# A DLRM tower with a CIN layer: diagonal blocks through DRAM, embT in runs of eight, 24 later one-hot pieces

## The chip, the core and the metric

One core of one Trainium2 chip. The time is the device time of one execution in microseconds (us), median of the runs shown. Engines are named as in the profile: PE (TensorE matmul), PEld (its weight load), DVE (VectorE), ACT (ScalarE), POOL (GpSimd), SP (SyncE, here only a DMA queue).

## The reference, cut to what matters

512 samples, 39 fields, 16 numbers per field. Ten tables have 1000 rows, eight have 1250, the other 21 have 12500 or 125000.

```python
e = stack([tbl_f[ids[:, f]] for f in range(39)], axis=1)      # 512 x 39 x 16
x = e; outs = []
for W in (W0, W1):                                            # 128 x (last*39)
    inter = (x[:, :, None, :] * e[:, None, :, :]).reshape(B, last * 39, 16)
    x = einsum('bid,hi->bhd', inter, W)
    outs.append(x.sum(axis=-1))
h = concatenate(outs + [dense_ctx], axis=1)                   # 512 x 272
h = relu(h @ W_top1 + b_top1); h = relu(h @ W_top2 + b_top2)
y = h @ W_top3
```

## The kernel before, in words

The batch is cut into four tiles of 128 samples (TILES), a tile into four columns (COLS) of 32 samples by 16 dims, that is 512 numbers a row. All float32 matmuls of size are done in pieces: a value is split into a high part (rounded, written by ACT) and the rest (by DVE), and two or three matmuls add up.

**Getting e.** `look_up` on POOL (L350) gathers one field of one tile by one indirect DMA: 21 for tile 0 and 35 for each later tile, 126 in all, in order. The other fields come from small tables in SBUF by one-hot matmuls: `small_first` (tile 0, 18 fields) and `small_later` (tiles 1 to 3, the first LATE = 4 fields, 12 pieces). A piece is: `spread` (PE copies the ids over 125 partitions), a comparison by DVE (`equal`, `hot_first`, `hot_later`) that leaves a one-hot matrix, `find_a` or `find_b` (PE, one-hot times table), then `pick` and `gather` on DVE (a masked product and a sum that pick one row of eight or sixteen). This stage, the prologue, ends when `split_emb` (ACT L657, DVE L827) has written the high and low parts of tile 0 into emb_split.

**A tile.** `transpose_emb` (PE L386) turns emb_split in four quarters of four dims, `take_embT` copies each quarter from PSUM into embT, whose columns are ordered (sample, dim). Then steps n, four to a column (three wide ones and one narrow one): `partners` (PE L427, L430) picks partner fields into sel_ps, `multiply` (DVE L853) multiplies by base_sb, `products_hi` (ACT) and `products_lo` (DVE) split the product, `main` (PE L446 to L450) adds it into x1_ps. `base_rows` (PE L394) and `take_base` (ACT) fetch the base fields of the next column. The steps of one tile run on into the next: its last five slots are steps -5 to -1 of the next tile, and `split_emb` of the next tile stands at step -5, its transposes at -4.

**Layer two.** x1 is transposed (`transpose_x1`, L410) and split; `gram` (PE L468 to L470) multiplies it with e_diag, a block diagonal matrix that holds e for eight samples at a time, and gives 320 columns per group of eight samples; `take_gram` (ACT) stores them, `layer2` (L478) multiplies by W1. The blocks of e_diag are made so: `emb_rows` (PE L400, four transposes a column) turns embT back, `take_emb_rows` (ACT) copies that to e_rows, and `diagonals` on SP (L332) issues eight DMAs a column, from e_rows in SBUF to e_diag in SBUF, 128 in all. t_ps, one PSUM bank, is shared in a fixed order (`t_uses`, waited on by `t_turn` and counted by t_free) by a quarter of the transposed embeddings, the base rows, the transposed x1 and emb_rows.

**What sets the order.** Every engine's list is written out by hand in `do_tile` of that engine; semaphores with constant counts join them. Constants come in one after another on SP's queue before the first `diagonals`; ACT and DVE wait for all six of consts_in, then split the dense features in the prologue (`dense3_r`, `wt1d3_r`).

Of the kernel before, what the change touches and what calls it, by code (L numbers as in the profile page):

```python
# [13 lines left out]
P = 128  # L14
# [6 lines left out]
GF = F + 1  # L21
# [4 lines left out]
SPLIT = 2 * F  # L26
# [11 lines left out]
LATE = 4  # L38
# [8 lines left out]
ROWS_IN_B = 80  # L47

# [36 lines left out]
def t_uses(first):  # L85


    uses = [("emb", 0), ("base", 0)] if first else [("tr", -1), ("emb", 0), ("base", 0), ("xT", -2)]
    for c in range(COLS - 1):
        uses += [("base", c + 1)] + ([] if first and c == 0 else [("xT", c - 1)]) + [("tr", c)]  # L90
    return uses


T_FIRST, T_LATER, T_END = t_uses(True), t_uses(False), [("tr", -1), ("xT", -2), ("xT", -1)]
# [16 lines left out]
def t_count(tile, use):  # L111

    if tile == 0:
        return T_FIRST.index(use) + 1
    before = (tile - 1) * len(T_LATER) + len(T_FIRST)
    if use == ("tr", -2):
        return before
    uses = T_END if tile == TILES else T_LATER
    return before + uses.index(use) + 1
# [7 lines left out]
def looked_up_fields(tile, p):  # L127

    first, end = part(p)
    return range(max(first, SMALL if tile == 0 else LATE), end)  # L130


def build(nc, ids, keys, tables_a, tables_b, marks, dense3, sel, ident, ones_col, w0a, w0b, w1, wt1, wt1d3, wt2, wt3, b1, b2, tables, out):
    ctx = ExitStack()
    with ctx:
# [14 lines left out]
        sel_r = sb("sel_r", [SPLIT, (CHUNKS + 2) * P], F32R)  # L150
# [11 lines left out]
        e_rows = sb("e_rows", [P, 2, NG, SPLIT])  # L162
        e_diag = [sb(f"e_diag{i}", [P, NG, 2, GB, GF], F32R) for i in range(COLS)]
        ones_sb = sb("ones_sb", [P, GB])
# [12 lines left out]
        y_sb = e_rows[0:1, :, :, :].rearrange("p c n f -> p (c n f)")[:, 0:B]  # L177

        marks_sb = sb("marks_sb", [P, 2 + SPAN_B])
        keys_sb = x1_sb[0:KEY_ROWS, 0, :].bitcast(I32)  # L180
        keys_r = embT[0:KEY_ROWS, 0:B // D, :].rearrange("p b d -> p (b d)")
        rows_r = embT[0:KEY_ROWS, B // D:B // D + 3, :].rearrange("p b d -> p (b d)")
# [3 lines left out]
        gram_flat = gram_sb[:, :, :].rearrange("p j b -> p (j b)")  # L186
        small_a = gram_flat[:, 0:NA * WA]
# [5 lines left out]
        mask_l = masks[:, 256:256 + (TILES - 1) * LATE * SPAN_A].rearrange("p (t f a) -> p t f a", f=LATE, a=SPAN_A)  # L193
        x1T_lo_flat = x1T_lo[0:KEYS_A, :, :, :].rearrange("p c n h -> p (c n h)")
        prod_lo_flat = prod_lo[:, :, :, :].rearrange("p s a n -> p (s a n)")
        hot_a = x1T_lo_flat[:, 0:NA * P]
        hot_b = prod_lo_flat[0:KEYS_B, 0:NB * P]
        end_a, end_b = NA * P, NB * P
        hot_l = [x1T_lo_flat[:, end_a:end_a + 2 * (B - P)].rearrange("k (f b) -> k f b", f=2),
                 prod_lo_flat[0:KEYS_A, end_b:end_b + 2 * (B - P)].rearrange("k (f b) -> k f b", f=2)]  # L200
# [3 lines left out]
        sel_sb = prod[0:SPLIT, 2, :, :].rearrange("p a n -> p (a n)")  # L204
        dense3_sb, wt1d3_sb = prod[0:LROWS, LAST, 0, :], prod[0:LROWS, LAST, 1, :]
# [6 lines left out]
        def four_of_e(x):  # L212
# [4 lines left out]
        h1_lo = e_diag[0][:, :, :, :, :].rearrange("p n s b f -> p (n s b f)")[:, 0:4 * E].rearrange(  # L217
            "p (k n) -> p k n", n=E)
# [23 lines left out]
        consts_in = sem("consts_in")  # L242
        w1_in = sem("w1_in")
# [8 lines left out]
        hot_done = sem("hot_done")  # L252
        found_done = sem("found_done")
# [7 lines left out]
        diag_ready = sem("diag_ready")  # L261
        emb_hi_done = sem("emb_hi_done")
        emb_lo_done = sem("emb_lo_done")
        emb_turned = sem("emb_turned")
# [37 lines left out]
        def _(sp):  # L302
# [7 lines left out]
            sp.dma_start(sel_sb, sel).then_inc(consts_in, 16)  # L310
            sp.dma_start(w0a_sb, w0a).then_inc(consts_in, 16)
            sp.dma_start(w0b_sb, w0b).then_inc(consts_in, 16)
            sp.dma_start(ones_sb[:, :], ones_col).then_inc(consts_in, 16)
            sp.dma_start(dense3_sb, dense3).then_inc(consts_in, 16)
            sp.dma_start(wt1d3_sb, wt1d3).then_inc(consts_in, 16)
            sp.dma_start(w1_sb[:, :, :], w1).then_inc(w1_in, 16)
            sp.dma_start(wt1_sb[:, :, :], wt1[0:2 * P, :].rearrange("(k p) n -> p k n", p=P)).then_inc(tower_in, 16)
# [4 lines left out]
            sp.wait_ge(diag_ready, COLS)  # L322
# [12 lines left out]

            for t in range(TILES + 1):
# [793 lines left out]
```

## Time and profile before

| | us |
|---|---|
| median of 3 runs | 267.53 (267.12 to 269.32) |
| the profiled execution, its own time | 269.44 |
| its span in the trace | 267.6 |
| POOL busy | 137.2 (51%), 126 gathers |
| PE / DVE / ACT busy | 228.8 / 181.8 / 165.8 |

The span is what the trace covers, the time is what the device took for the launch; 1.8 us lie around the span. PEclk is the clock that TensorE was granted, as a share of 2.4 GHz (5 means 1.2 GHz).

### The profile page before, as it was taken

To read this page: it belongs to the slowest core of one execution; us is meant where nothing else is said; L and a number is where in the kernel's file an instruction comes from. 1 tells how busy PE (TensorE), PEld (TensorE's weight loads), DVE (VectorE), ACT (ScalarE), POOL (GpSimd) and SP (SyncE) were. 2 spreads that over 40 slices of the span, in tenths; PEclk is the share of its full clock that TensorE was granted. 3 is DMA by queue.
4 is the path that set the end of the run, shared out by engine and by line. 5 is a ranking of instruction groups with operands and counts; after the bars stand their busy time and mean duration, and the time that the engine had idled before them with its cause. 6 is when DMAs were issued, how large, how long until landed. Compare 5 with 4: busy or idle time off the path is not lost.

```text
span 267.6 us, 3691 instructions
## 1 busy us (share of the span) xinstructions
PE 228.8 (85%) x1306; PEld 196.1 (73%) x1306; DVE 181.8 (68%) x225; ACT 165.8 (62%) x260; POOL 137.2 (51%) x130
## 2 busy tenths in 40 slices
PE   1873457977948999999899999998999999879996
PEld 1853444755736788998777889876788998669994
DVE  3499958689824989767769985776988659552200
ACT  6922034564638889426998963389898157799122
POOL 4778778787777887787778778750000000000000
PEclk9996756899995999999999999999999999999999
DMA  6996000021121001111220021212001010210000
GB/s 185 272 369 210 6 10 7 5 30 19 21 31 23 12 5 21 18 18 19 28 35 9 8 29 11 27 15 32 8 0 23 4 25 0 33 19 0 2 0 0
DMA packets 25713, 10.63 MB, mean 40 GB/s; under 512 B 21880, under 2 KB 24536, under 8 KB 25487
## 3 DMA queue, kind: packets, MB, share of 16 engines
q1 hardware_dynamic: 21663, 9.36, 14.4%
q0 software_dynamic: 4032, 1.04, 4.3%
q8 instruction: 10, 0.16, 0.3%
q14 instruction: 8, 0.07, 0.1%
HBM read 7.82 MB, written 0.00 MB: 29 GB/s over the span
## 4 chain that ended last, share of the span: by engine, by line
POOL 51%; PE 23%; issue 15%; ACT 7%; DMA 2%; DVE 1%; POOLq 0%; ACTq 0%
POOL emb L350 51%; PE gz_ps L478 7%; ACT gram_sb L657 3%; PE x_ps L446 2%; PE x_ps L447 2%; PE x_ps L448 2%; PE sel_ps L427 1%; ACT prod_hi L657 1%; PE gz_ps L468 1%; ACT embT L657 1%; PE gz_ps L470 1%; PE gz_ps L469 1%; DMA emb<-tbl_dram,ids_sb 1%; DMA ids_sb<-ids_dram 1%; PE sel_ps L641 1%
## 5 line engine op out<-in xcount | busy, mean ns | idle before, releaser
L350 POOL DMA_INDIRECT emb<-tbl_dram,ids_sb x126 | 137.0, 1088 | 40.9 <-issue 38.1
L827 DVE TENSOR_TENSOR prod_lo<-prod,prod_hi 128x1024 fp32r<-128x1024 f32 x48 | 58.6, 1221 | 24.0 <-ACT prod_hi L657 23.6
L657 ACT ACTIVATE prod_hi<-prod 128x1024 fp32r<-128x1024 f32 x64 | 60.4, 946 | 17.4 <-DVE prod L853 16.6
L853 DVE TENSOR_TENSOR prod<-sel_ps,base_sb 128x1024 f32<-128x1024 f32 x48 | 58.4, 1219 | 9.8 <-PE sel_ps L427 7.6
L446 PE MATMUL x_ps<-prod_hi,w_hi 128*128 128x512 f32 x96 | 40.2, 419 | 5.0 <-DVE prod_lo L827 3.4
L657 ACT ACTIVATE gram_sb<-gz_ps 128x320 f32<-128x320 f32 x64 | 42.5, 772 | 2.6 <-PE gz_ps L470 2.6
L478 PEld LDWEIGHTS gz_ps<-gram_sb,w_sb 128*128 128x128 f32 x312 | 37.1, 192 | 2.7 <-ACT gram_sb L657 1.7
L447 PE MATMUL x_ps<-prod_lo,w_hi 128*128 128x512 f32 x96 | 38.8, 404 | 0.0
L448 PE MATMUL x_ps<-prod_hi,w_lo 128*128 128x512 f32 x96 | 38.3, 399 | 0.0
L478 PE MATMUL gz_ps<-gram_sb,w_sb 128*128 128x128 f32 x312 | 37.7, 276 | 0.5 <-ACT gram_sb L657 0.5
L427 PE MATMUL sel_ps<-embT,sel_r 78*128 78x512 f32 x96 | 33.2, 430 | 2.2 <-ACT embT L657 1.1
L446 PEld LDWEIGHTS x_ps<-prod_hi,w_hi 128*128 128x128 f32 x96 | 18.7, 195 | 12.0 <-ACT x_sb L657 4.0
L657 ACT ACTIVATE base_sb<-t_ps 128x512 f32<-128x512 f32 x16 | 9.6, 598 | 20.1 <-PE t_ps L394 20.1
L448 PEld LDWEIGHTS x_ps<-prod_hi,w_lo 128*128 128x128 f32 x96 | 18.7, 195 | 4.4
L447 PEld LDWEIGHTS x_ps<-prod_lo,w_hi 128*128 128x128 f32 x96 | 18.8, 196 | 3.6
L468 PE MATMUL gz_ps<-e_diag,x1T_hi 128*128 128x320 f32 x64 | 20.2, 316 | 1.4 <-DVE x1T_lo L827 1.4
L469 PE MATMUL gz_ps<-e_diag,x1T_hi 128*128 128x320 f32 x64 | 19.8, 309 | 0.0
L470 PE MATMUL gz_ps<-e_diag,x1T_lo 128*128 128x320 f32 x64 | 19.7, 308 | 0.0
L427 PEld LDWEIGHTS sel_ps<-embT,sel_r 78*128 78x128 f32 x96 | 15.7, 193 | 4.4 <-issue 2.0
L386 PE MATMUL gz_ps<-ident_sb,emb_split 128*78 128x128 f32 x44 | 8.4, 345 | 11.7 <-DVE emb_split L827 11.2
L386 PEld LDWEIGHTS gz_ps<-ident_sb,emb_split 128*78 128x78 f32 x44 | 6.0, 163 | 13.2 <-DVE emb_split L827 6.5
L827 DVE TENSOR_TENSOR x1T_lo<-t_ps,x1T_hi 128x512 fp32r<-128x512 f32 x16 | 11.0, 689 | 6.5 <-ACT x1T_hi L657 6.3
(120 smaller groups left out, 313.8 us busy)
## 6 DMA issues: line engine op xcount, KB each, us to landing
w_sb<-w_dram SPq DMA_DIRECT2D x1, 2496.0 KB, 15.9
e_diag<-e_rows SPq DMA_DIRECT2D x128, 19.5 KB
emb<-tbl_dram,ids_sb POOLq DMA_INDIRECT x126, 2.4
wt_sb<-wt_dram SPq DMA_DIRECT2D x2, 512.0 KB, 16.7
gram_sb<-tables_a_dram SPq DMA_DIRECT2D x1, 640.0 KB, 4.7
gram_sb<-tables_b_dram SPq DMA_DIRECT2D x1, 640.0 KB, 7.1
prod<-w0a_dram SPq DMA_DIRECT2D x1, 448.0 KB
prod<-w0b_dram SPq DMA_DIRECT2D x1, 448.0 KB
```

Source lines behind the costliest of these rows:

```text
L350: pool.indirect_dma_start(emb[:, tile, f * D:(f + 1) * D], None, tables[f], bass.IndirectOffsetOnAxis(ap=ids_sb[:, tile * F + f:tile * F + ...
L427: mm = nc.tensor.matmul(sel_ps[s % 2][:, a, :], selector(1 + 2 * s + a), column(c), start=True, stop=True)
L446: nc.tensor.matmul(x1_ps[:, :], w0_hi[:, k, :], hi, start=(k == 0), stop=False)
L447: nc.tensor.matmul(x1_ps[:, :], w0_hi[:, k, :], lo, start=False, stop=False)
L448: mm = nc.tensor.matmul(x1_ps[:, :], w0_lo[:, k, :], hi, start=False, stop=False)
L468: nc.tensor.matmul(o, x1T_hi[:, c % COLS, g, :], e_hi, start=True, stop=False)
L469: nc.tensor.matmul(o, x1T_hi[:, c % COLS, g, :], e_lo, start=False, stop=False)
L470: nc.tensor.matmul(o, x1T_lo[:, c % COLS, g, :], e_hi, start=False, stop=True).then_inc(g_done, 1)
L478: mm = nc.tensor.matmul(z_ps[:, 0:P], w1_sb[:, j, :], gram_sb[:, j, :], start=(j == 0), stop=(j == F - 1))
L657: return nc.scalar.activation(o, i, ACT.Copy)
L827: return nc.vector.tensor_tensor(o, whole, hi, ALU.subtract)
L853: nc.vector.tensor_tensor(prod[:, s, :, :], sel_ps[s % 2][:, :, :], base, ALU.mult).then_inc(mult_done, 1)
```

## The change

Three parts. (1) The diagonal blocks no longer come from embT: after `split_emb` of a tile SP writes emb_split to a DRAM tensor by 16 DMAs, waits for them, and reads the blocks into e_diag by 32 DMAs. `emb_rows`, `take_emb_rows` and their turns of t_ps go. emb_split is laid out (dim, part and field) and carries a column of ones and one of zeros, so the ones that DVE wrote into e_diag go too. (2) embT is laid out (group of eight samples, dim, sample), so that a copy out of PSUM writes runs of eight numbers. (3) LATE becomes 18, 10, 10 and 4 fields for tiles 0 to 3: 24 pieces instead of 12, in three batches of eight, whose comparison is done by ACT as relu(1 - |x|); POOL issues 114 gathers. Beside these: the dense features are loaded later and split within tile 0, at steps 4 and 5; sel_r is copied by ACT; e_diag is zeroed by 4 instead of 16 instructions; `keep_busy` adds three matmuls whose result nobody reads.

```diff
-LATE = 4
+LATE = [SMALL, NA, NA, 4]
+LATER = [(t, f) for t in range(1, TILES) for f in range(LATE[t])]
+BATCH = 8
...
-        emb_split = sb("emb_split", [P, SPLIT, D])
-        embT = sb("embT", [SPLIT, P, D], F32R)
+        emb_split = sb("emb_split", [P, D, 2 * GF])
+        embT = sb("embT", [SPLIT, COLS * NG, D, GB], F32R)
...
             def diagonals(tile):
-                for c in range(-1 if tile > 0 else 0, 0 if tile == TILES else COLS - 1):
-                    sp.wait_ge(t_free, t_count(tile, ("tr", c)))
-                    for g in range(GB):
-                        rows = slice(g * D, (g + 1) * D)
-                        sp.dma_start(e_diag[c % COLS][rows, :, :, g, 0:F].bitcast(F32),
-                                     e_rows[rows, c % 2, :, :].rearrange("p n (s f) -> p n s f", s=2),
-                                     ).then_inc(diag_in[c % COLS], 16)
+                sp.wait_ge(emb_lo_done, count(tile, PARTS, PARTS))
+                for c in range(COLS):
+                    for g in range(NG):
+                        to = bass.AP(e_dram, ((tile * COLS + c) * GB * D * NG + g) * 2 * GF,
+                                     [[D * NG * 2 * GF, GB], [NG * 2 * GF, D], [1, 2 * GF]])
+                        sp.dma_start(to, emb_split[slice(c * CB + g * GB, c * CB + (g + 1) * GB), :, :]
+                                     ).then_inc(emb_stored, 16)
+                sp.wait_ge(emb_stored, 16 * COLS * NG * (tile + 1))
+                if tile == 0:
+                    sp.wait_ge(diag_zero, COLS)
+                for c in range(COLS):
+                    if tile > 0:
+                        sp.wait_ge(g_done, count(tile, SLOTS, NG * (c - COLS + 1)))
+                    for k in range(GB):
+                        sp.dma_start(e_diag[c][slice(k, P, GB), k, :, :].bitcast(F32),
+                                     e_dram[tile, c, k, :, :, :]).then_inc(diag_in[c], 16)
...
-                    copy(emb_split[:, first:end, :].bitcast(F32R),
-                         emb[:, tile, first * D:end * D].rearrange("p (f d) -> p f d", d=D),
+                    copy(emb_split[:, :, first:end].bitcast(F32R),
+                         emb[:, tile, first * D:end * D].rearrange("p (f d) -> p d f", d=D),
...
+                e_hi, e_lo = e_diag[c % COLS][:, :, g, 0:GF], e_diag[c % COLS][:, :, g, GF:2 * GF]
...
             small_first()
-            small_later()
-            pe.wait_ge(picked_done, 4 + TILES - 1)
-            pe.wait_ge(consts_in, 6 * 16)
+            spread_batch(0)
+            spread_batch(1)
+            find_batch(0)
+            spread_batch(2)
+            find_batch(1)
+            find_batch(2)
+            keep_busy(2, 512)
+            pe.wait_ge(picked_done, 4 + len(BATCHES))
+            pe.wait_ge(consts_in, 3 * 16)
...
+                    if first and n == 4:
+                        dense_high()
...
+                act.wait_ge(spread_done, 3 + i)
+                if i > 0:
+                    act.wait_ge(hot_later_done, i)
+                nc.scalar.activation(apart[:, 0:n], source[:, 0:n], ACT.Abs,
+                                     bias=marks_sb[0:KEYS_A, MARKS - 2:MARKS - 1]).then_inc(apart_done, 1)
+                act.wait_ge(apart_done, i + 1)
+                nc.scalar.activation(hot_l[i][:, 0:n], apart[:, 0:n], ACT.Relu, scale=-1.0,
+                                     bias=marks_sb[0:KEYS_A, MARKS - 1:MARKS]).then_inc(hot_later_done, 1)
...
             act.wait_ge(w0_sum, 1)
             copy(w0_hi[:, :, :].rearrange("p k h -> p (k h)"), w0a_sb).then_inc(w0_hi_done, 1)
+            hot_batch(2)
...
+                    if first and n == 5:
+                        dense_low()
...
-            hot_later()
-            split_emb(0, range(1))
-            nc.vector.tensor_copy(sel_r[:, :], sel_sb).then_inc(sel_ready, 1)
+            pick_batch(0)
+            pick_batch(1)
             dve.wait_ge(w0_hi_done, 1)
...
-            pick_later()
-            ...
-            split_emb(0, range(1, PARTS))
+            pick_batch(2)
+            split_emb(0)
```

## Rows read from the trace of the kernel before

**Rows 1.** The page: granted clock in 40 slices; the chain; three groups by line.

```profile
PEclk9996756899995999999999999999999999999999
POOL 51%; PE 23%; issue 15%; ACT 7%; DMA 2%; DVE 1%; POOLq 0%; ACTq 0%
L468 PE MATMUL gz_ps<-e_diag,x1T_hi 128*128 128x320 f32 x64 | 20.2, 316 | 1.4 <-DVE x1T_lo L827 1.4
```

**Rows 2.** The waits: engine, line, releaser, total us, times, longest.

```profile
ACT emb_split L657 <- DMA emb<-tbl_dram,ids_sb: 12.5, 4, 7.4
```

**Rows 3.** The chain in order of time (start, us): gathers 50, 56, 114.

```profile
70.75 0.94 POOL emb L350
...
78.24 0.94 POOL emb L350
...
160.13 1.25 POOL emb L350
```

**Rows 4.** Timeline of ACT where tile 1 starts: start, us, instruction, idle before.

```profile
75.39 0.69 ACT L657 ACTIVATE emb_split<-emb 128x288 fp32r<-128x288 f32 x2
80.71 0.34 ACT L657 ACTIVATE emb_split<-emb 128x160 fp32r<-128x160 f32 x1 [4.64 <-DMA emb<-tbl_dram,ids_sb]
...
88.10 0.60 ACT L657 ACTIVATE base_sb<-t_ps 128x512 f32<-128x512 f32 x1 [0.96 <-PE t_ps L394]
```

**Rows 5.** Timeline of all engines where tile 3 starts.

```profile
175.92 0.43 PE L400 MATMUL t_ps<-ident_sb,embT 78*128 78x78 f32 x4
...
179.70 0.34 ACT L657 ACTIVATE emb_split<-emb 128x160 fp32r<-128x160 f32 x1 [0.28 <-DMA emb<-tbl_dram,ids_sb]
...
180.89 0.41 ACT L657 ACTIVATE e_rows<-t_ps 128x312 f32<-128x312 f32 x1
181.20 1.95 ACT L657 ACTIVATE embT<-gz_ps 78x512 fp32r<-78x512 f32 x2
...
184.70 1.06 ACT L657 ACTIVATE prod_hi<-prod 128x1024 fp32r<-128x1024 f32 x1
...
185.05 0.69 PE L427 MATMUL sel_ps<-embT,sel_r 78*128 78x512 f32 x2 [0.68 <-ACT embT L657]
...
186.02 0.60 ACT L657 ACTIVATE base_sb<-t_ps 128x512 f32<-128x512 f32 x1 [0.26 <-PE t_ps L394]
```

**Rows 6.** Stretches: us, busy of PE, PEld, DVE, ACT, POOL (instructions), granted clock, DMA.

```profile
22.00:24.00 2.00, 0.00 (x0) 0.00 (x0) 2.00 (x3) 0.80 (x1) 1.68 (x2) 0.51 1.04 326
...
80.00:81.00 1.00, 0.00 (x0) 0.00 (x0) 0.00 (x0) 0.29 (x2) 0.69 (x2) 0.54 0.12 17
...
131.00:180.00 49.00, 46.96 (x282) 40.45 (x282) 37.48 (x42) 35.79 (x57) 37.30 (x34) 1.00 0.16 20
```

**Rows 7.** Timeline of the prologue.

```profile
7.68 1.26 PE L566 MATMUL sel_ps<-embT 40*79 40x128 f32 x8
...
20.95 1.22 DVE L950 TENSOR_REDUCE emb<-gram_sb 128x64 f32<-128x1024 f32 x1
...
26.02 0.68 DVE L827 TENSOR_TENSOR dense_r<-prod,dense_r 32x512 fp32r<-32x512 f32 x1
26.09 1.06 PE L569 MATMUL gz_ps<-gram_sb,prod_lo 125*128 125x128 f32 x4
...
28.65 0.72 PE L569 MATMUL t_ps<-gram_sb,x1T_lo 125*128 125x128 f32 x4
...
34.97 1.90 PE L386 MATMUL gz_ps<-ident_sb,emb_split 128*78 128x128 f32 x8 [5.15 <-DVE emb_split L827]
```

**Rows 8.** Timeline of ACT and DVE inside tile 0, steps 4 and 5.

```profile
57.62 1.05 ACT L657 ACTIVATE prod_hi<-prod 128x1024 fp32r<-128x1024 f32 x1
...
58.70 1.23 DVE L827 TENSOR_TENSOR prod_lo<-prod,prod_hi 128x1024 fp32r<-128x1024 f32 x1 [0.75 <-ACT prod_hi L657]
```

**Rows 9.** By tile: ns min/median/max, first and last start.

```profile
L332 SPq DMA_DIRECT2D e_diag<-e_rows x128: 585/600/1604, 53.5 to 236.5; - x128
...
L657 ACT ACTIVATE base_sb<-t_ps x16: 597/597/600, 40.3 to 218.3; 128x512 f32<-128x512 f32 x16
```

More of the change, by code:

```diff
@@ L47 @@
 ROWS_IN_B = 80
+SEL_ROWS = 80
+MARKS = 2 + SPAN_B + 2
 def base_fields():
@@ L85, in t_uses, with pieces, gathered @@
 def t_uses(first):
-    uses = [("emb", 0), ("base", 0)] if first else [("tr", -1), ("emb", 0), ("base", 0), ("xT", -2)]
+    uses = [("emb", 0), ("base", 0)] if first else [("emb", 0), ("base", 0), ("xT", -2)]
     for c in range(COLS - 1):
-        uses += [("base", c + 1)] + ([] if first and c == 0 else [("xT", c - 1)]) + [("tr", c)]
+        uses += [("base", c + 1)] + ([] if first and c == 0 else [("xT", c - 1)])
     return uses
-T_FIRST, T_LATER, T_END = t_uses(True), t_uses(False), [("tr", -1), ("xT", -2), ("xT", -1)]
+def pieces(batch):
+    out = []
+    for k, (t, f) in enumerate(batch):
+        if out and out[-1][0] == t:
+            out[-1][3] += 1
+        else:
+            out.append([t, f, k, 1])
+    return out
+def gathered(tile):
+    if tile == 0:
+        return 4
+    ends = [t for batch in BATCHES for t, _, _, _ in pieces(batch)]
+    return 4 + len(ends) - ends[::-1].index(tile)
+T_FIRST, T_LATER, T_END = t_uses(True), t_uses(False), [("xT", -2), ("xT", -1)]
 BEGIN = -5
@@ L532, in do_tile @@
                         partners(tile, 0)
-                    if n == -4:
-                        emb_rows(tile, -1)
-                        if not last:
-                            for q in range(4):
-                                transpose_emb(tile, q)
+                    if n == -4 and not last:
+                        for q in range(4):
+                            transpose_emb(tile, q)
                     if n == -3 and not last:
@@ L559, in do_tile, with spread, eighth @@
                         transpose_x1(tile, c - 1)
-                    if s == 2 and n >= 0 and not last:
-                        emb_rows(tile, c)
-            def spread(row, keys, b0, n, o):
-                nc_keys = rows_r[0:KEY_ROWS, row:row + 1].to_broadcast([KEY_ROWS, keys])
-                return nc.tensor.matmul(o[0:keys, 0:n], nc_keys, keys_r[:, b0:b0 + n], start=True, stop=True)
+            def spread(row, keys, b0, o):
+                nc_keys = rows_r[:, row:row + 1].to_broadcast([KEY_ROWS, keys])
+                return nc.tensor.matmul(o[0:keys, :], nc_keys, keys_r[:, b0:b0 + P], start=True, stop=True)
+            def eighth(pair, k):
+                return pair[:, k // 4, k % 4 * P:(k % 4 + 1) * P]
             def find_a(one_hot, f, o):
@@ L674, in take_embT @@
                     act.wait_ge(emb_turned, count(tile, 3, min(q + 1, 3)))
-                done = copy(embT[:, :, 4 * q:4 * q + 4].rearrange("p b d -> p d b"),
-                            emb_ps(tile, q)[0:SPLIT, :].rearrange("p (d b) -> p d b", d=4))
-                done.then_inc(t_free if q == 2 else embT_done, 1)
+                copy(*embT_quarter(tile, q)).then_inc(t_free if q == 2 else embT_done, 1)
             def take_base(tile, c):
@@ L762, in do_tile @@
                             take_gram(tile, i // NG - 2, i % NG)
-                    if n == -4:
-                        take_emb_rows(tile, -1)
-                        if not last:
-                            for q in range(4):
-                                take_embT(tile, q)
+                    if n == -4 and not last:
+                        for q in range(4):
+                            take_embT(tile, q)
                     if n == -1:
@@ L775, in do_tile @@
                         take_x1T(tile, c - 1)
-                    if s == 3 and n != -1 and not (last and n > 0):
-                        take_emb_rows(tile, c)
                     if s == 3 and (n < 0 or not last):
```

247 lines of the change are left out of this document (121 added, 126 removed).

## The prediction, made before the changed kernel was run

> **What bounds the kernel now.** The page comes first. Its chain says POOL 51% [rows 1], and a reader could conclude that each gather taken away is worth its own time. The waits say otherwise: ACT waited for gathers 12.5 us in all, 7.4 of it in one piece in the prologue [rows 2]. The chain follows POOL because POOL is always busy, and a wait of 0.28 us is enough to bring the chain to it. What counts is the wait where each tile starts: 4.64 us at tile 1 [rows 4] and 0.28 at tile 3 [rows 5] (0.21 at tile 2, by subtraction: 12.5 - 7.4 - 4.64 - 0.28). So POOL bounds tile 0 and is only just level later.
>
> Next the stretches: over the 49.0 us from the start of tile 2 to that of tile 3 PE is busy 46.96 [rows 6]. From tile 1 on PE is the bound, with 2.04 us of idle in a tile. The timeline shows where much of that lies: where a tile starts, PE waits for the embT copies [rows 5]. Inside tile 0, which has no layer two yet, the bound is a loop of DVE and ACT: prod_lo waits 0.75 us for prod_hi [rows 8], and nothing is left over on ACT just there. Last the clock: 5 to 7 tenths in slices 4 to 7, and again 5 in slice 13, behind the 4.64 us wait [rows 1, 6].
>
> **Gathers.** 126 become 114: 6 fewer for tile 1, 6 fewer for tile 2. Tile 1's last one is then number 50, not 56: 70.75 in place of 78.24 [rows 3], 7.5 us earlier, landing at about 73.2 (before, issue at 78.24 and use at 80.71 [rows 3, 4]). ACT is through with the first two parts at 76.1 [rows 4], so the wait is gone. Tile 3's last one is number 114, at 160.13 [rows 3], used at 179.70 [rows 5]: 17 us of slack. The bound of tile 1 becomes ACT's own arrival, 76.1 plus whatever tile 0 loses.
>
> **Prologue.** DVE sheds two comparisons, the dense split, the sel_r copy and the ones, and gets more picks. But the new stage is a relay of PE, ACT and DVE. Pick 4 is done when the reduce of 20.95 starts [rows 7]; eight spreads take 1.26, so two batches are spread by 22.2. Eight finds are 16 records: one per 0.213 us at 26.09, (1.06 - 0.42)/3, one per 0.14 at 28.65, (0.72 - 0.30)/3 [rows 7], so 3.4 us a batch at half clock and 2.3 at full. The clock stood at half from 22 to 24 [rows 6]. With a slow first batch: finds 22.2 to 25.6, third spread to 26.8, second batch to 29.1; the third batch's comparison is two ACT copies of 1024 at 1.06 [rows 5], done at 28.9, so its finds end at 31.4. DVE: pick at 29.1, 1.22; two reduces, 1.4; the W0 low part, 1.25; pick 3, 1.22; two reduces, 1.4; the split, 1.1 to 1.6: 36.7 to 37.2. With full clock, 1.1 earlier; with all three batches slow, about 1 later. Before, PE started the transposes at 34.97 [rows 7]. So tile 0 starts 0.8 to 3.2 late; I take 1.7.
>
> **Dense.** Out of the prologue (counted above), into tile 0. ACT's two copies of 512 columns (0.60 each [rows 9], about 1.05 with overlap) stand ahead of the prod_hi at 57.62 for which DVE already waits [rows 8]. Then dense_low adds two subtractions of 0.68 [rows 7], 1.3, to the DVE list. Both lie on the loop: +2.3, 0 if I misread its slack.
>
> **The new embT layout.** A quarter took 1.95 for two on ACT, about 0.9 apiece net [rows 5]; a plain copy of 512 columns takes 0.60 [rows 9], some 0.5 net. In tile 0 the last quarter is 0.4 shorter. The split itself now reads with a step of 16 numbers per element where it read a straight run. No row has such a read; the old embT write has such a step, and cost (1.0 - 0.6)/512 = 0.8 ns an element more. By that 624 elements cost ACT and DVE up to 0.5 each per tile, 0 as the other end. I take 0.5, hidden at tiles 1 to 3 behind the e_rows copy that leaves ACT. The Trainium skill ("Vector Engine (DVE) Microarchitecture Reference", section "Measured stream behaviour on trn2") says that a port keeps its rate only with runs of at least two adjacent words and gives 1.75 ns a column in place of 1.05 for sources that step every element. By that this kernel's runs of eight write at full rate, and the split pays 0.4 us a tile, an estimate; the old embT copies agree in direction.
>
> **First boundary.** 76.1 + 1.7 - 0.4 + 2.3 = 79.7 against 80.71: -1.0. And with no wait PE keeps its clock: the base rows came 88.10 - 80.71 = 7.4 after the last part at tile 1, 186.02 - 179.70 = 6.3 at tile 3 [rows 4, 5]: -1.1.
>
> **Tiles 1 to 3.** embT's four quarters end 1.6 earlier on ACT, but PE then has work in hand: of its idle it regains the 0.68 [rows 5] and about 0.5 beyond. The four emb_rows groups of 0.43 [rows 5] overlap their neighbours and cost PE some 0.25 each; the one ahead of the transposes was hidden, the other three give 0.7. Sum -2.0 a tile; at least 0.8 (the 0.68 and little else), at most 3.0 (all of 2.04 idle and four groups): -6.0 for three.
>
> **Tail.** One e_rows group and two copies of 0.41 [rows 5] less between the last columns: -0.6, from 0 to -1.3.
>
> **The diagonal blocks** cost nothing while SP has time. Per tile 16 stores and 32 loads. An issue took 0.60, at most 1.60 [rows 9]. 16 x 0.6 + 2.4 + 8 x 0.6 + 2.4 (the landing of a gather as the nearest, above) = 19 us until the first column is in, needed some 35 us after the split. Loads for column 3 wait for the last gram of the tile before, behind them only the next tile's stores; a whole tile's issues are 29 us of 47. The cover is SP's idleness. POOL's queue, PE's t_ps turns and the zeroing (earlier than any use) stay clear. The three dummy matmuls fill waits of PE.
>
> **Sum.** -1.0 - 1.1 - 6.0 - 0.6 = -8.7. The profiled execution's 269.44 becomes 260.7; it lay 1.9 above the median, so the median 267.53 becomes 258.8.
>
> **Rivals.**
> - *Full clock at the start* (0.17). The relay keeps PE busier between 22 and 33, the dummies follow; if the clock then holds into tile 0, the start is 0.9 better than taken and tile 0's first column, fed by matmuls at half clock, runs about 2 better. For: slices 4 to 7. Against: DVE's last picks leave PE idle for some 3 us, and one such hole was followed by 0.54 before [rows 6]. About 255.
> - *The start eats the gain* (0.17). All finds slow, split reads dear, dense fully on the loop, 0.8 a tile: 76.1 + 3.2 + 2.3 = 81.6, +0.9; -1.1, -2.4, 0: -2.6, 265.
> - *The round trip binds; slower* (0.06). Price: an SP issue. If all cost the 1.60 of the dearest [rows 9], 48 take 77 us a tile against 47: about +30 for each of three tiles, 350. It decides from 49/48 = 1.0 us an issue, where the gain is used up; between, 1.1 us gives about 53 us a tile and 267.5 - 8.7 + 18 = 277. For: they write DRAM and wait. Against: median 0.60 with as many pieces per DMA. The skill ("DMA: Bandwidth & Descriptors", "Anatomy of one DMA — SWDGE (gpsimd) path") puts about 2.0 us fixed on a DMA, mostly the write receipt, heaviest to HBM; by that the chain has two such, an estimate of 4 us inside 16 us of slack.
> - *Gathers were not the matter and neither is the rest* (0.08): PE's idle only moves, e_rows was cover, gram (64 x 3 matmuls of 0.316 [rows 1]) loses a little on its runs of 40. Eight to ten ns on each of 192 is 2 us. 266, within 1%.
>
> Forecast itself 0.52.
>
> **Range and chances.** From 253.5 (the first rival with better tiles) to 265.0 (the second). 1% is 2.7 us, about what a measurement here tells from no change. Faster by more: below 264.9, that is forecast, first rival and half of the second, 0.80; within 1%: 0.14; slower 0.06.
>
> **What would show it.** ACT's waits for gathers only in the prologue; embT copies near 0.6; first transposes at 36 to 37; the prod_hi behind the dense copies about 1 us later in its column; 47 us from tile to tile; no wait of gram for a DMA. Wrong: a wait of PE for e_diag, an SP issue near 1 us, gram matmuls above 0.32, or a start past 38.

## The result, and the profile after

The changed kernel takes 266.89 us (median of 20 runs, 264.03 to 269.64), the kernel before, run beside it, 268.39 (20 runs, 267.12 to 269.95). The ratio is 0.9884, with a 95% interval of 0.9855 to 0.9913. Ratios here and below compare fast runs only: eight of the changed kernel's twenty, those of 268.02 us and more, count as slow and are left out of its ratio, but not of its median. So the change gains 3.1 us by the ratio and 1.5 by the medians, where 8.7 were forecast, and 266.9 lies above the range of 253.5 to 265.0. The profiled execution took 266.45 us with a span of 264.7; before, 269.44 with 267.6.

First the page of the changed kernel: busy time of each engine, the clock in 40 slices of 6.62 us, the chain.

```profile
PE 232.7 (88%) x1292; PEld 197.2 (75%) x1292; DVE 182.0 (69%) x210; ACT 164.2 (62%) x239; POOL 126.2 (48%) x118
...
PEclk9997967799779999999999999999999999999999
...
PE 64%; DVE 15%; ACT 13%; issue 5%; DMA 1%; SPq 0%; DVEq 0%; ACTq 0%
```

The chain, 51% POOL before [rows 1], no longer holds POOL at all: the gathers are off the path. The fall of the clock behind the late gather at tile 1 (the 5 in slice 13, [rows 1]) is gone, but there is a new one: slices 11 and 12 show 7, where the row before shows 9. It lies inside tile 0.

The timeline of ACT, changed kernel, at the marks that also stand in [rows 4, 9]: the base rows of each tile's first column, and the last part of tile 1's split (its three parts are one row here).

```profile
81.85 1.44 ACT L689 ACTIVATE emb_split<-emb 128x288 fp32r<-128x288 f32 x3
...
88.62 0.60 ACT L689 ACTIVATE base_sb<-t_ps 128x512 f32<-128x512 f32 x1 [0.95 <-PE t_ps L418]
...
136.20 0.60 ACT L689 ACTIVATE base_sb<-t_ps 128x512 f32<-128x512 f32 x1 [0.95 <-PE t_ps L418]
...
183.83 0.60 ACT L689 ACTIVATE base_sb<-t_ps 128x512 f32<-128x512 f32 x1 [0.95 <-PE t_ps L418]
```

No part of the split waits for a gather. The last part starts at 82.82 (the three end at 83.29, and the last takes 0.47) against 80.71 before, and the base rows at 88.62 against 88.10 [rows 4]. From there a tile takes 47.58 and 47.63, where it took 48.94 and 48.98 (base rows before at 88.10, 137.04 and 186.02). Below, this time from the base rows of one tile to those of the next is called the period. These starts are the ruler for what follows.

| stretch | before | after | difference | predicted |
|---|---|---|---|---|
| to the base rows of tile 1 | 88.10 | 88.62 | +0.5 | -3.3 |
| to those of tile 3 | 97.92 | 95.21 | -2.7 | -4.0 |
| to the end of the span | 81.6 | 80.9 | -0.7 | -1.4 |
| sum | 267.6 | 264.7 | -2.9 | -8.7 |

The predicted -3.3 is -1.0 (first boundary), -1.1 (clock) and the 1.2 of the first new embT (0.68 and 0.5), which falls ahead of tile 1's base rows; the last row holds what is then left of the third tile's 2.0 (0.8) and the tail's 0.6.

**Where tile 0 lost its time.** The timeline of the prologue of the changed kernel, then of PE, ACT and DVE in tile 0.

```profile
22.16 3.53 PE L579 MATMUL gz_ps<-gram_sb,prod_lo 125*128 125x128 f32 x16
...
29.09 2.05 PE L579 MATMUL gz_ps<-gram_sb,x1T_hi 125*128 125x128 f32 x16 [0.40 <-ACT x1T_hi L830]
...
36.37 1.97 PE L410 MATMUL gz_ps<-ident_sb,emb_split 128*79 128x128 f32 x8 [3.51 <-DVE emb_split L869]
37.52 0.59 ACT L689 ACTIVATE embT<-gz_ps 79x512 fp32r<-79x512 f32 x1 [5.22 <-PE gz_ps L410]
```

```profile
59.08 0.62 ACT L689 ACTIVATE dense_r<-z1T 96x512 fp32r<-96x512 f32 x1
59.60 0.62 ACT L689 ACTIVATE wt1d_r<-z2T 96x512 fp32r<-96x512 f32 x1
...
61.20 1.24 DVE L869 TENSOR_TENSOR prod_lo<-prod,prod_hi 128x1024 fp32r<-128x1024 f32 x1 [1.79 <-ACT prod_hi L689]
63.08 0.68 DVE L869 TENSOR_TENSOR dense_r<-z1T,dense_r 32x512 fp32r<-32x512 f32 x1
63.77 0.68 DVE L869 TENSOR_TENSOR wt1d_r<-z2T,wt1d_r 32x512 fp32r<-32x512 f32 x1
65.74 1.06 ACT L689 ACTIVATE prod_hi<-prod 128x1024 fp32r<-128x1024 f32 x1 [3.57 <-DVE prod L893]
...
65.76 0.73 PE L441 MATMUL sel_ps<-embT,sel_r 79*128 79x512 f32 x2 [1.61 <-DVE prod L893]
69.26 0.39 PE L461 MATMUL x_ps<-prod_lo,w_hi 128*128 128x512 f32 x1
70.19 0.63 PE L461 MATMUL x_ps<-prod_lo,w_hi 128*128 128x512 f32 x1
...
79.11 1.32 ACT L689 ACTIVATE gram_sb<-gz_ps 128x320 f32<-128x320 f32 x2 [1.78 <-PE gz_ps L481]
```

The first transposes start at 36.37 against 34.97 [rows 7], +1.4. The same lateness is found at the base rows of column 2, 58.59 against 57.13. Then the dense work lies on the loop as the prediction had it: prod_lo waits 1.79 us for a prod_hi behind two dense copies, 0.75 before [rows 8], and the two subtractions follow on DVE. ACT's timeline of the kernel before has the two marks to compare with:

```profile
61.70 1.06 ACT L657 ACTIVATE prod_hi<-prod 128x1024 fp32r<-128x1024 f32 x1 [2.02 <-DVE prod L853]
...
72.35 1.32 ACT L657 ACTIVATE gram_sb<-gz_ps 128x320 f32<-128x320 f32 x2
```

The prod_hi after the dense work stands at 65.74; before it stood at 61.70, so the dense work has cost 4.04 - 1.46 = 2.6. But the first gram copy, 79.11, stood at 72.35 before: 6.8 late, 2.7 more than the 4.04. The pair at 69.26 and 70.19 points to the reason: one matmul of 512 columns takes 0.39 and a later one of the same line 0.63. Windows of the changed kernel: the stretch in which PE lacks work (called the hole below), and three behind it (the figure right behind the five engines is the granted clock).

```profile
64.00:66.00 2.00, 0.39 (x2) 0.24 (x2) 1.94 (x3) 0.26 (x1) 1.58 (x2) 1.00 0.26 39
68.00:70.00 2.00, 1.25 (x5) 0.91 (x5) 2.00 (x3) 0.77 (x1) 1.44 (x2) 0.92 0.25 43
70.00:72.00 2.00, 1.67 (x4) 0.75 (x3) 1.68 (x2) 0.30 (x1) 1.85 (x1) 0.50 0.17 26
72.00:74.00 2.00, 1.65 (x6) 1.55 (x7) 0.72 (x1) 1.74 (x3) 1.49 (x2) 0.50 0.09 7
```

PE, whose operands come late by way of DVE, worked 0.39 us of the two behind the dense work; from about 70 to 76 it runs at 1.2 GHz in place of 2.4. That is the price that the sum left out: 6.8 late where 1.46 + 2.6 = 4.1 can be told from the engines' work. All this is read from one execution, of 266.45 us; whether the clock fell in tile 0 of those of 264 us as well, no trace shows.

### The profile page after: what moved, and what is told of

It reads as the page before. It is cut to its first block, busy times and chain, and to the rows that moved or that the text cites. A ratio compares the mean times of both kernels' runs of the same rounds, so it can differ in the third digit from the quotient of the medians.

```text
span 264.7 us, 3671 instructions
## 1 busy us (share of the span) xinstructions
PE 232.7 (88%) x1292; PEld 197.2 (75%) x1292; DVE 182.0 (69%) x210; ACT 164.2 (62%) x239; POOL 126.2 (48%) x118
## 3 DMA queue, kind: packets, MB, share of 16 engines
HBM read 10.35 MB, written 2.62 MB: 49 GB/s over the span
## 4 chain that ended last, share of the span: by engine, by line
PE 64%; DVE 15%; ACT 13%; issue 5%; DMA 1%; SPq 0%; DVEq 0%; ACTq 0%
PE gz_ps L489 13%; PE x_ps L460 8%; ACT gram_sb L689 7%; PE x_ps L461 7%; PE x_ps L462 7%; PE sel_ps L441 6%; DVE prod_lo L869 4%; ACT prod_hi L689 3%; PE gz_ps L579 3%; PE gz_ps L479 3%; DVE gram_sb L989 2%; DVE prod L893 2%; PE gz_ps L481 2%; PE gz_ps L480 2%; PE t_ps L424 2%
## 5 line engine op out<-in xcount | busy, mean ns | idle before, releaser
L378 POOL DMA_INDIRECT emb<-tbl_dram,ids_sb x114 | 126.0, 1105 | 37.2 <-issue 34.5
L441 PE MATMUL sel_ps<-embT,sel_r 79*128 79x512 f32 x96 | 32.7, 424 | 2.5 <-DVE prod L893 2.5
L479 PE MATMUL gz_ps<-e_diag,x1T_hi 128*128 128x320 f32 x64 | 21.0, 328 | 1.4 <-DVE x1T_lo L869 1.4
L441 PEld LDWEIGHTS sel_ps<-embT,sel_r 79*128 79x128 f32 x96 | 17.0, 200 | 4.6 <-DVE prod L893 3.3
L480 PE MATMUL gz_ps<-e_diag,x1T_hi 128*128 128x320 f32 x64 | 19.8, 310 | 0.0
L689 ACT ACTIVATE x_sb<-x_ps 128x512 f32<-128x512 f32 x16 | 9.8, 611 | 13.7 <-PE x_ps L464 13.4
L479 PEld LDWEIGHTS gz_ps<-e_diag,x1T_hi 128*128 128x128 f32 x64 | 12.0, 188 | 4.8 <-DVE x1T_lo L869 1.7
```

Source lines behind the costliest of these rows:

```text
L378: pool.indirect_dma_start(emb[:, tile, f * D:(f + 1) * D], None, tables[f], bass.IndirectOffsetOnAxis(ap=ids_sb[:, tile * F + f:tile * F + ...
L441: mm = nc.tensor.matmul(sel_ps[s % 2][:, a, :], selector(1 + 2 * s + a), column(c), start=True, stop=True)
L479: nc.tensor.matmul(o, x1T_hi[:, c % COLS, g, :], e_hi, start=True, stop=False)
L480: nc.tensor.matmul(o, x1T_hi[:, c % COLS, g, :], e_lo, start=False, stop=False)
L689: return nc.scalar.activation(o, i, ACT.Copy)
```

## The experiments

The theory after the comparison: the dense work in tile 0 costs 2.6 itself and about 2.7 more by the clock that falls behind it; of the per-tile gain, the split with its stepped read takes back what was to be hidden. The rivals: the clock falls in tile 0 for another reason than the dense work (the removed emb_rows is one candidate), the diagonal DMAs or the gathers still cost.

**Dense work in tile 1.**

```
-                    if first and n == 4:
+                    if tile == 1 and n == 5:
                         dense_high()
...
-                    if first and n == 5:
+                    if tile == 1 and n == 6:
                         dense_low()
```

> The changed kernel with dense_high and dense_low moved from steps 4 and 5 of tile 0 to steps 5 and 6 of tile 1, where ACT and DVE wait for TensorE. Theory A (the dense split on tile 0's loop costs twice: about 2.6 us by itself and about 2.9 us more because the hole it leaves on TensorE is followed by a fall to 1.2 GHz between 69 and 76 us): 5 us faster than the changed kernel, median near 261.5, no fall of the clock after 60 us. Theory B (the dense split costs its own 2.6 us only, the clock falls anyway, for another reason): near 264.3, clock still 5 somewhere between 60 and 80 us. Theory C (the time is set elsewhere): no difference, 266 to 267.

263.40 us (261.44 to 265.65), ratio to the kernel before 0.9796 (0.9758 to 0.9834). That is 3.5 less than the changed kernel in the medians and 2.4 by the ratios, whose intervals don't touch. It lies between the two theories, 261.5 and 264.3. Tile 1 to tile 2 still takes 47.60. So the dense work costs nothing once PE is the bound, and its whole cost arose in tile 0. But the clock, against theory A, still fell once, between columns 2 and 3, whose base rows lie 11.2 us apart (59.35 and 70.54) where they lay 9.7 apart in the kernel before (57.13 and 66.82). Windows of this kernel:

```profile
66.00:68.00 2.00, 1.21 (x3) 0.83 (x4) 2.00 (x2) 0.95 (x1) 1.66 (x2) 0.74 0.28 39
68.00:70.00 2.00, 2.00 (x6) 1.41 (x5) 1.89 (x3) 0.00 (x0) 1.73 (x1) 0.50 0.22 43
```

No dense work stands near it, and PE's waits just ahead of it were short, 0.75 and 0.79 us. So the dense work is not needed for the clock to fall.

**Extra matmuls in tile 0.**

```
+            def hold(tile):
+                if tile == 0:
+                    for _ in range(HOLD):
+                        nc.tensor.matmul(gz_ps[0], sel_r[0:SPLIT, 0:P], sel_r[0:SPLIT, 0:512], start=True, stop=True)
...
+                    if n < SLOTS + BEGIN - 2:
+                        hold(tile)
```

> The changed kernel with two more matmuls of 512 columns in each step 0 to 8 of tile 0, into a PSUM bank that nobody reads then; the dense split stays where the change put it. Theory A (clock): TensorE stays at 2.4 GHz from about 50 us on, tile 0 is 2 to 3 us shorter, median near 264, and the runs lie closer together than the 264.0 to 269.6 of the changed kernel. Theory B (the half clock did not cost anything, the DVE loop sets the time): no faster, up to 1 us slower through the 18 dummies.

265.92 us (263.59 to 269.52), 0.9872 (0.9831 to 0.9913), which can't be told from the changed kernel's 0.9884. The clock still fell (slice 11, granted 0.55 and 0.60 from 68 to 72). In this one execution tile 0 was 2.2 us shorter than in the changed kernel's (44.69 against 46.90 from its first base rows to those of tile 1), as theory A has it, but it began 0.9 later, and the times show no gain. Fillers alone did not keep the clock.

**Four late pieces a tile**, as before the change, without the third batch (126 gathers).

```
-LATE = [SMALL, NA, NA, 4]
+LATE = [SMALL, 4, 4, 4]
...
-            spread_batch(2)
...
-            find_batch(2)
...
-            hot_batch(2)
...
-            pick_batch(2)
```

> The changed kernel with LATE = 18, 4, 4, 4, that is 12 later pieces in two batches and 126 gathers as before; all else as changed. Theory A (in the changed kernel tile 1 no longer waits for gathers because tile 0 has become some 6 us longer; the third batch costs more than its gathers save): tile 0 starts about 2.5 us earlier, at 34, and tile 1 waits for the 56th gather, landed at 80.7, 1 to 2 us; the median is 0 to 2 us below the changed kernel's. Theory B (the 12 gathers fewer are what the change gains): 3 to 5 us slower than the changed kernel, near 270.

268.87 us (267.76 to 271.54), 1.0032 (1.0005 to 1.0059). That is 2.0 us slower than the changed kernel in the medians and 4.0 by the ratios, nearer to theory B. Tile 0's base rows come at 36.04, 5.7 us earlier than in the changed kernel. The first transposes start 3.7 earlier, at 32.71 against 36.37, the third batch's price in these two executions. The other 2.0 lie between transposes and base rows, where a group of four transposes took 0.60 us here and 1.06 in the changed kernel: a full against a half clock. The old waits return. ACT's timeline of this kernel, the last parts of tiles 1 and 3:

```profile
81.82 0.47 ACT L687 ACTIVATE emb_split<-emb 128x160 fp32r<-128x160 f32 x1 [4.09 <-DMA emb<-tbl_dram,ids_sb]
...
182.24 0.47 ACT L687 ACTIVATE emb_split<-emb 128x160 fp32r<-128x160 f32 x1 [2.78 <-DMA emb<-tbl_dram,ids_sb]
```

```profile
PEclk9995997768695999999999999997999999999999
```

Behind each wait the clock falls (slices 13 and 28). So the twelve pieces more than pay for what they add to the prologue.

**Dense in tile 1 and the extra matmuls together** (the two diffs above).

> Both edits: dense split in tile 1 and two dummy matmuls a step in tile 0. If the clock in tile 0 is what varies between runs, the median is at or below that of the dense move alone, near 260.5, with a spread under 1 us; if the dummies get in the way, 0.5 to 1 us above it.

262.01 us (261.14 to 264.27), 0.9787 (0.9749 to 0.9825). The page's clock of this kernel, and windows of it:

```profile
PEclk9997975799999999999999999999999999999999
```

```profile
66.00:68.00 2.00, 1.95 (x9) 1.23 (x7) 2.00 (x3) 1.24 (x2) 1.46 (x2) 1.00 0.22 35
70.00:72.00 2.00, 2.00 (x11) 1.62 (x10) 2.00 (x3) 0.83 (x2) 1.59 (x2) 1.00 0.25 39
```

```profile
83.32 0.60 ACT L698 ACTIVATE base_sb<-t_ps 128x512 f32<-128x512 f32 x1 [0.96 <-PE t_ps L419]
...
130.94 0.60 ACT L698 ACTIVATE base_sb<-t_ps 128x512 f32<-128x512 f32 x1 [0.98 <-PE t_ps L419]
```

From slice 9 on the clock is full, and it is so in the profiles of all six kernels below that keep both edits. The columns of tile 0 now lie 9.1 and 9.7 us apart, and tile 1's base rows come at 83.32 against 88.62, 5.3 us earlier. The four kernels side by side, from the first base rows of tile 0 to those of tile 1, one execution each:

| us | dense in tile 0 | dense in tile 1 |
|---|---|---|
| no extra matmuls | 46.90 | 42.96 |
| extra matmuls | 44.69 | 41.65 |

Taking the dense work away is worth 3.9 us without the fillers and 3.0 with them; the fillers are worth 2.2 with the dense work in place and 1.3 without it. The period of later tiles, 47.62, is unchanged. Both numbers expected, 260.5 and a spread under 1 us, were missed: it is 262.0 and 3.1. Against the first experiment the fillers are worth 1.4 in the medians and 0.2 by the ratios (0.9796 and 0.9787), with intervals that overlap: the clock's part is seen in the profiled executions, and is not a sure gain.

The next experiments are built on this kernel, as its clock holds in tile 0. What they tell is read from the time between base rows of tiles 1, 2 and 3.

**No diagonal DMAs.**

```
-            def diagonals(tile):
-                ...
-                    pe.wait_ge(diag_in[c % COLS], count(tile, 16 * GB, 16 * GB if c >= 0 else 0))
+                    pe.wait_ge(diag_zero, COLS)
```

> Base is the kernel of e4. All 192 DMAs of the diagonal blocks are left out, so e_diag stays zero and layer two and the output are not computed from e. Theory A (SP's round trip through DRAM lies in slack): tile to tile 47.6 us as in e4, median within 0.5 us of e4's 262. Theory B (the 3.9 MB a run or the waits on SP slow the gathers, or the gram matmuls wait for blocks): 1 us or more below e4.

261.70 us (260.21 to 263.37), 0.9743 (0.9702 to 0.9784), period 47.6 as with them. This kernel leaves out the blocks, so its output is not computed from e. 192 DMAs a run, through DRAM and back, cost nothing here. They write 2.62 MB and read 2.62, by the two pages, more than the 3.9 of the expectation.

**The emb_rows groups back**, without their DMAs.

```
+            def emb_rows(tile, c):
+                t_turn(tile, ("tr", c))
+                for g in range(NG):
+                    at = ((c % COLS) * NG + g) * P
+                    mm = nc.tensor.transpose(
+                        t_ps[:, g * SPLIT:(g + 1) * SPLIT],
+                        embT_flat[:, at:at + P].bitcast(F32),
+                        ident_sb[0:SPLIT, 0:SPLIT])
+                mm.then_inc(t_full, 1)
...
+            def take_emb_rows(tile, c):
+                act.wait_ge(t_full, t_count(tile, ("tr", c)))
+                copy(e_rows[:, c % 2, :, :].rearrange("p n f -> p (n f)"), t_ps[:, 0:NG * SPLIT]).then_inc(t_free, 1)
```

> Base is the kernel of e4. The four transposes a column (emb_rows) and their copy by ACT (take_emb_rows) are put back with their turns of t_ps, without DMAs; nobody reads the copy. Theory A (the prediction's own term): 0.7 us a tile through TensorE, tile to tile 48.3 in place of 47.6, run 2 to 2.5 us above e4. Theory B (they were cover, another wait takes their place): under 0.3 us a tile.

265.53 us (263.75 to 267.73), 0.9906 (0.9867 to 0.9944), period 48.51: the groups cost 0.89 us a tile, where the prediction took 0.7.

```profile
86.98 0.60 ACT L716 ACTIVATE base_sb<-t_ps 128x512 f32<-128x512 f32 x1 [0.98 <-PE t_ps L422]
...
135.48 0.60 ACT L716 ACTIVATE base_sb<-t_ps 128x512 f32<-128x512 f32 x1 [0.95 <-PE t_ps L422]
```

**The split reads straight runs** in ACT and DVE.

```
-                         emb[:, tile, first * D:end * D].rearrange("p (f d) -> p d f", d=D),
+                         emb[:, tile, first * D:end * D].rearrange("p (d f) -> p d f", d=D),
```

> Base is the kernel of e4. ACT and DVE read emb for the split as straight runs (the same count of numbers, in an order that is wrong for the layout), so only the step of 16 numbers in the read is gone; the output is then computed from permuted embeddings. Theory A (the stepped read is what TensorE waits for at each tile start: emb_split copies of 160 columns take 0.48 us now against 0.34 before, and TensorE waits 1.1 us a tile for DVE's split against 0.58): copies back at 0.34, wait 0.6, tile to tile 47.1. Theory B (not on the path): 47.6 as in e4.

258.77 us (257.87 to 260.79), 0.9677 (0.9636 to 0.9718), period 46.99; its output is computed from misplaced numbers. The stepped read costs 0.63 us a tile on the path.

```profile
81.26 0.60 ACT L698 ACTIVATE base_sb<-t_ps 128x512 f32<-128x512 f32 x1 [0.96 <-PE t_ps L419]
...
128.24 0.60 ACT L698 ACTIVATE base_sb<-t_ps 128x512 f32<-128x512 f32 x1 [0.96 <-PE t_ps L419]
```

The lines by tile (ns: least, median, most), first of the changed kernel, then of this one.

```profile
L689 ACT ACTIVATE emb_split<-emb x12: 469/513/684, 28.9 to 178.0; 128x288 fp32r<-128x288 f32 x4, 128x176 fp32r<-128x176 f32 x4, 128x160 fp32r<-128x160 f32 x4
L869 DVE TENSOR_TENSOR emb_split<-emb,emb_split x12: 410/446/652, 34.9 to 178.7; 128x288 f32<-128x288 f32 x4, 128x176 f32<-128x176 f32 x4, 128x160 f32<-128x160 f32 x4
```

```profile
L698 ACT ACTIVATE emb_split<-emb x12: 317/356/466, 29.0 to 169.7; 128x288 fp32r<-128x288 f32 x4, 128x176 fp32r<-128x176 f32 x4, 128x160 fp32r<-128x160 f32 x4
L878 DVE TENSOR_TENSOR emb_split<-emb,emb_split x12: 318/338/461, 34.9 to 170.2; 128x288 f32<-128x288 f32 x4, 128x176 f32<-128x176 f32 x4, 128x160 f32<-128x160 f32 x4
```

Each row has three forms, so least, median and most are the three parts. They sum to 1.67 against 1.14 on ACT and 1.51 against 1.12 on DVE: 0.53 and 0.39 a tile. The least are the last parts, of 160 columns: on DVE 0.41 against 0.32, 0.09 more. ACT's three parts stand one behind the other ahead of DVE's last part, and PE's transposes wait for that one: 0.53 + 0.09 = 0.62, the 0.63 of the period. Who waits for it is in the waits of the changed kernel (engine, line, releaser, total us, times, longest), and of this one:

```profile
PE gz_ps L410 <- DVE emb_split L869: 6.9, 4, 3.5
```

```profile
PE gz_ps L411 <- DVE emb_split L878: 4.5, 4, 3.1
```

Less the longest, which is the prologue's, three tiles hold 3.4 and 1.4 us: 1.13 and 0.47 each. The difference, 0.66, agrees with the period's 0.63.

**Twenty late pieces in place of 24** (118 gathers).

```
-LATE = [SMALL, NA, NA, 4]
+LATE = [SMALL, NA, 6, 4]
```

> Base is the kernel of e4, LATE = 18, 10, 6, 4: 20 later pieces in batches of 8, 8 and 4, 118 gathers. If the third batch costs the prologue in proportion, tile 0 starts about 2 us earlier than in e4 and the last gather lands near 168, just ahead of tile 3's need near 170: median 260. If the relay of the third batch costs the same whatever its size, or the gathers bind again (a wait above 1 us at tile 3): 262 or more.

259.31 us (258.94 to 262.08), 0.9688 (0.9649 to 0.9728). The waits show gathers only in the prologue, and the third batch's comparison on ACT is half as wide, 512 columns. This version leaves nothing out, and has the lowest median and ratio of all versions that compute the whole output, 9 us under the kernel before. The earlier start that was expected is not in its trace: tile 0's base rows come at 42.30, against 41.67 in the kernel that it is built on. That the fewer pieces make it faster than the 262.01 is likely and not sure, as the intervals of the ratios, taken against different runs of the kernel before, touch (0.9728 and 0.9749); its profiled span, 259.5, is no shorter than that kernel's 259.3.

**embT in the old order** of samples and dimensions.

```
-            return (embT[:, :, 4 * q:4 * q + 4, :].rearrange("p x d k -> p d x k"),
-                    emb_ps(tile, q)[0:SPLIT, :].rearrange("p (d x k) -> p d x k", d=4, k=GB))
+            return (embT_flat[0:SPLIT, :].rearrange("p (b d) -> p d b", d=D)[:, 4 * q:4 * q + 4, :],
+                    emb_ps(tile, q)[0:SPLIT, :].rearrange("p (d b) -> p d b", d=4))
```

> Base is the kernel of e4. The copies of the transposed embeddings write the old order (sample, dim), one number at a step of 16, so that the blocks of e_diag no longer fit and the output is computed from misplaced samples. Read from the trace, tile to tile. Theory A (the copies are on TensorE's path, as predicted): copies of 512 columns at 1.02 to 1.08 us in place of 0.60, tile to tile 1.1 us above e4's 47.6 (what is left of 48.98 after emb_rows, 0.89, and the split's stepped read, -0.62). Theory B (TensorE has work in hand): under 0.5 us.

One run, 265.5, whose output is computed from misplaced samples. Periods 48.46 and 48.50: the layout is worth 0.84 to 0.88 us a tile; the sum had 0.68 + 0.5.

```profile
85.93 0.60 ACT L698 ACTIVATE base_sb<-t_ps 128x512 f32<-128x512 f32 x1 [0.26 <-PE t_ps L419]
...
134.39 0.60 ACT L698 ACTIVATE base_sb<-t_ps 128x512 f32<-128x512 f32 x1 [0.26 <-PE t_ps L419]
```

**Two parts of the split moved ahead**, to steps 8 and 9 of the tile before, for tiles 2 and 3, on the version with twenty pieces.

```
+                    if 0 < tile < TILES - 1 and n in (8, 9):
+                        split_emb(tile + 1, [n - 8])
...
-                        split_emb(tile)
+                        split_emb(tile, range(2 if tile > 1 else 0, PARTS))
```

> Base is the kernel of e8 (20 pieces). For tiles 2 and 3 the first two of the three parts of the split are done by ACT and DVE at steps 8 and 9 of the tile before, where both wait for TensorE, and only the last part stays at the tile's start. Theory A (the split's stepped reads are on the path at the tile's start only because all three stand there): tile to tile 46.5 to 47.0 for tiles 2 and 3 in place of 47.6, median 258 or below. Theory B (the parts take the place of other work of ACT and DVE that is as urgent): 47.6 or more, 259.5 or above.

260.66 us (260.52 to 261.6), 0.9707 (0.9674 to 0.974): no gain over the 0.9688 of the version that it is built on. Tile 1 to 2 takes 47.12, 0.5 less, near theory A's 46.5 to 47.0; tile 2 to 3 takes 47.62. There the last part, still in its place, starts behind a gather once more:

```profile
173.34 0.49 ACT L698 ACTIVATE emb_split<-emb 128x160 fp32r<-128x160 f32 x1 [0.27 <-DMA emb<-tbl_dram,ids_sb]
```

With the first parts away, the last part is next in line, and its data is only just there. The wait is 0.27 of the 0.5 that this tile does not gain; the rest is not explained.

**emb_rows back, dense in tile 1, no extra matmuls.** Theory A puts the fall of the clock on the missing emb_rows, whose matmuls had filled PE.

> The changed kernel with the dense split in tile 1, as e1, and emb_rows with its copy put back as in e6, without the dummies of e2. Question: did the removal of emb_rows itself let the clock fall in tile 0? Theory A: yes; with them the columns of tile 0 follow each other at 9.7 us as before and no slice after 50 us shows a lower clock, and the run is as fast as e1 in spite of 0.9 us more a tile. Theory B: no; the clock falls as often as in e1 and the run is 2 to 2.7 us slower than e1, near 266.

266.89 us (264.94 to 268.06), 0.993 (0.9895 to 0.9964), period 48.55. The page's clock:

```profile
PEclk9997979786999999999999999999999999999999
```

Slices 8, 9 and 10 are at 7, 8 and 6: it fell in tile 0 all the same, somewhat earlier, as theory B has it. The missing emb_rows are not what makes it fall.

**The changed kernel without its three dummy matmuls.**

```
-                    keep_busy(1, 256)
...
-            keep_busy(2, 512)
```

> The changed kernel without its three dummy matmuls (keep_busy); nothing else. Theory A (they do not keep the clock up at the start, the hole behind the third batch is too long): the same as the changed kernel, 266 to 267, first column no later than 41.7. Theory B (they help): 1 to 2 us slower, first column at 43 or later.

268.10 us (267.41 to 268.84), 0.9984 (0.9958 to 1.0009). Its page:

```profile
PEclk9995987686959999999999999999999999999999
```

Tile 0 starts 1.25 us later (42.97 against 41.72), tile 1's base rows come 2.2 later (90.86), and slices 8 to 12 have more at half clock. The three dummies are worth about 1.2 us in the medians, 2.7 by the ratios and 2.2 in the profiled spans (266.9 and 264.7), and without them no gain of the change can be told from noise. The prediction called them fillers of waits and gave them no price.

## Why the prediction was wrong, step by step

**What held.** The gathers left the path: no wait but 1.8 us in the prologue. The first transposes came at 36.37, inside 36 to 37, +1.4 for 1.7 taken. In that there is some luck: in kernels of the same prologue they came between 36.3 (dense in tile 1 with the extra matmuls) and 40.0 (old embT order), past the 38 that was named as a sign of being wrong. The embT copies take 0.59. The dense work cost 2.6 for 2.3 taken, by the way described. The diagonal blocks cost nothing, shown by leaving them out; SP's issues, by tile:

```profile
L361 SPq DMA_DIRECT2D e_diag<-e_dram x128: 477/589/1713, 49.6 to 213.2; - x128
...
L352 SPq DMA_DIRECT2D e_dram<-emb_split x64: 656/657/797, 36.3 to 189.7; - x64
```

The median is 0.59, far from the 1.0 from which that rival decided. The first of gram's three matmuls:

```profile
L479 PE MATMUL gz_ps<-e_diag,x1T_hi x64: 307/312/418, 78.5 to 240.5; 128*128 128x320 f32 x64
```

Its median is 312 ns against 310 before. Its mean rose from 316 [rows 1] to 328, past the 320 named as a sign of being wrong; the other two stand at 310 and 311, with 309 and 308 before. With emb_rows back and the same runs of 40 the first one's mean is 319, so most of that rise does not come from the layout. A tile takes 47.6 where the sign named 47.

**First boundary: failed, the largest miss.** The sum had 79.7 for the last part's start; it was 82.82, 3.1 late. Of that the start of tile 0 with its embT takes 0.2 (1.46 for 1.7 - 0.4), the dense size 0.3 (2.6 for 2.3), and the 2.7 found above go with the stretch at a granted clock of 0.50 in tile 0. The step added the dense work's own durations on the loop and stopped there. It knew, for tile 1, that a wait of PE is followed by half clock, and counted 1.1 for it, but did not ask the same of the hole that the dense work would make. It gave the clock in tile 0 only as a rival on the good side (full clock at the start, 0.17). The experiments show what the dense work cost in tile 0, 2.4 us by the ratios and 3.9 in the profiled executions, or 3.0 where the fillers stand. For the clock they bear out the cure, not one cause: with the dense work away it still fell once, with fillers alone it fell too, with both it held in all seven executions that were profiled. What decides when it falls stays open.

**Clock at tile 1 and the first embT.** Predicted 1.1 and 1.2; from the last part to the base rows it took 5.80 for 7.39: 1.6 of 2.3. The clock does hold at tile 1. What is missing belongs to the step below.

**2.0 a tile: failed, measured 1.35.** The parts, measured singly by the periods: emb_rows 0.89 (0.7 taken), embT's layout 0.86 (1.18 taken; with the 0.7 that is 1.88, which the prediction rounded up to 2.0), stepped split -0.63 (hidden, 0 taken): 1.12, so about 0.2 is left for which no single part stands. The failed step is "hidden at tiles 1 to 3 behind the e_rows copy that leaves ACT". The size was right, 0.5 for 0.53 on ACT and 0.39 on DVE. The cover was wrong, for the split is a relay: PE's transposes wait for DVE's low part, which waits for ACT's high part, so ACT's excess on all three parts, 0.53, and DVE's on the last, 0.09, come one after the other. The e_rows copy stood behind the split in ACT's queue (180.89 and 179.70, [rows 5]); taking that away can't shorten what is ahead of it. The Trainium skill ("Vector Engine (DVE) Microarchitecture Reference", section "Measured stream behaviour on trn2") says that a port keeps its full rate only where its elements come in runs of at least two adjacent words. By that, the prediction's estimate was 0.4 a tile; the trace agrees with the 0.39 on DVE.

**Tail and what is left of the third tile:** 1.4 taken, 0.7 measured. Of the 0.8 for emb_rows in the last tile and the 0.6 of the tail about half came. No run takes them apart.

**Which rival.** The fourth, 266 (0.08), lies nearest to 266.9, and outside the stated range. It is not what happened: the gathers did matter, since with the twelve back the kernel was 2.0 us slower or more, and the e_rows groups were no mere cover, as they cost 0.89 a tile. "The start eats the gain", 265 (0.17), is not it either: in this execution the start was on time, and the loss came in the middle of tile 0. The range ended at that rival because no case combined an expected start with a clock that falls later in tile 0.

**Slips in the working.** The wait at tile 2 by the subtraction shown is 0.18, not 0.21. The first rival comes to 255.9, not "about 255". Forecast, first rival and half of the second add up to 0.775, not 0.80. None of them changes the account.

## What to carry to other kernels

Work moved into a stretch where DVE and ACT hold the loop costs its duration, and it can cost PE's clock as well: here 2.6 and, in the execution profiled, 2.7. Put it where PE is the bound, where the same work cost nothing. Before calling an excess hidden, ask whether the cover stands ahead of it or behind it on the path: in this relay of ACT, DVE and PE the path paid ACT's excess on every part and DVE's on the last.

## What the runs showed of the hardware

A copy that reads with a step of 16 numbers costs ACT 0.47 to 0.48 us for 160 columns in the changed kernel, where the straight read of before took 0.34 [rows 4, 5]. The time of one kernel went roughly with its mean granted clock: of the changed kernel's twenty executions the nine at 0.961 took 264.0 to 266.9 us, the eleven at 0.942 to 0.955 266.1 to 269.6. Even the second batch of finds, 16 records of the same instructions, took 2.05 us in the changed kernel's profiled execution and 3.78 in that of the kernel without diagonal DMAs, and tile 0's base rows came at 41.7, 44.1 and 45.0 in three kernels with the same prologue (dense in tile 1 with the extra matmuls; the same without diagonal DMAs; the same with emb_rows). Under such scatter one span says little of a part in tile 0, while the period between later tiles agreed to 0.1 us; that is why the parts were measured there.
